# Joining a sparse low-rank expert layer to the attention block in front of it, with its weights split on GpSimd

**Profile.** One profiled execution on the slowest core, in us unless ns is written; L12 is line 12 of the kernel. 1 busy time (PEld: TensorE's weight loads), 2 busy tenths in 40 slices (PEclk: granted clock), 3 DMA queues, 4 the chain that ended last, 5 costly groups with the idle time before them and its releaser, 6 DMA issues. The chain is left out here.

```text
span 1524.8 us, 25454 instructions
## 1 busy us (share of the span) xinstructions
PE 1440.9 (94%) x7696; PEld 1197.1 (79%) x7696; DVE 1020.6 (67%) x2549; ACT 857.6 (56%) x2184; POOL 537.7 (35%) x467
## 2 busy tenths in 40 slices
PE   6999999999999999999979999998799999985898
PEld 4788888888888888888867888887677777763687
DVE  7776667666677666776645333354788888997543
ACT  2766556665566655666543333212798989993110
POOL 5574465644656446563220000023433222101500
PEclk9999999999999999999999999999999999997999
DMA  5010010101101011000021111106445444403000
GB/s 169 10 47 15 28 43 21 34 14 27 41 21 34 14 27 41 21 14 8 8 84 42 63 61 42 55 0 110 98 77 105 77 103 78 84 1 114 8 21 28
DMA packets 37517, 71.98 MB, mean 47 GB/s; under 512 B 4992, under 2 KB 5376, under 8 KB 36864
## 3 DMA queue, kind: packets, MB, share of 16 engines
q1 hardware_dynamic: 29664, 55.35, 11.5%
q0 software_dynamic: 7776, 15.73, 7.2%
HBM read 60.58 MB, written 10.49 MB: 47 GB/s over the span
## 5 line engine op out<-in xcount | busy, mean ns | idle before, releaser
L822 ACT ACTIVATE a_probs<-a_probs,a_least 128x512 f32<-128x512 f32 (+3 forms) x256 | 143.0, 560 | 162.4 <-DVE a_least L683 157.7
L405 POOL TENSOR_TENSOR a_rotated<-a_by_cos,a_by_sin 128x512 f32<-128x512 f32 x80 | 103.7, 1296 | 223.8 <-DVE a_by_sin L706 221.7
L691 DVE TENSOR_TENSOR a_probsT_lo<-ps_out,a_probsT_hi 128x512 fp32r<-128x512 f32 (+3 forms) x256 | 118.6, 484 | 67.2 <-ACT a_probsT_hi L830 66.0
L830 ACT CAST a_probsT_hi<-ps_out 128x512 fp32r<-128x512 f32 (+3 forms) x256 | 101.5, 427 | 91.3 <-PE ps_out L556 90.5
L1774 ACT ACTIVATE a_probs<-a_probs,a_least 128x128 f32<-128x128 f32 (+3 forms) x256 | 142.1, 560 | 3.6 <-issue 1.8
L1658 DVE CUSTOM_DVE_ANT_0 a_probs<-ps_gate,a_causal 128x128 f32<-128x128 f32 (+3 forms) x256 | 117.1, 486 | 29.5 <-PE ps_gate L1508 19.4
L882 ACT ACTIVATE a_probs<-a_probs,a_inverse 128x128 f32<-128x128 f32 (+3 forms) x256 | 123.1, 553 | 9.6 <-DVE a_inverse L724 8.6
L64 PE MATMUL ps_up<-a_wo_hi,a_attended_hi 128*128 128x512 f32 x280 | 114.7, 410 | 6.6 <-DVE a_attended_lo L1738 1.7
L415 POOL TENSOR_TENSOR a_query_lo<-a_rotated,a_query_hi 128x512 fp32r<-128x512 f32 x64 | 82.6, 1291 | 107.6 <-ACT a_query_hi L842 107.6
L683 DVE CUSTOM_DVE_ANT_0 a_probs<-ps_out,a_causal 128x512 f32<-128x512 f32 (+2 forms) x192 | 101.1, 552 | 28.2 <-PE ps_out L66 28.1
L1666 DVE TENSOR_TENSOR a_probsT_lo<-ps_out,a_probsT_hi 128x384 fp32r<-128x384 f32 (+1 forms) x192 | 108.9, 596 | 2.6 <-ACT a_probsT_hi L1783 2.4
(11 more groups left out here) (271 smaller groups left out, 4083.3 us busy)
## 6 DMA issues: line engine op xcount, KB each, us to landing
a_raw<-in_wq SPq DMA_DIRECT2D x36, 256.0 KB, 2.7
a_raw<-in_wo SPq DMA_DIRECT2D x36, 256.0 KB, 2.7
a_stacked_q<-a_spill_q POOLq DMA_DIRECT2D x48, 128.0 KB, 4.6
a_stacked_k<-a_spill_k POOLq DMA_DIRECT2D x24, 256.0 KB, 4.3
f_raw<-in_gate SPq DMA_DIRECT2D x14, 256.0 KB, 2.8
f_raw<-in_up SPq DMA_DIRECT2D x14, 256.0 KB, 3.0
f_raw<-in_down SPq DMA_DIRECT2D x14, 256.0 KB, 3.6
a_raw<-in_wk SPq DMA_DIRECT2D x12, 256.0 KB, 2.8
```

The source lines that it names most:

```text
L405: nc.gpsimd.tensor_tensor(rotated[:], by_cos[:], by_sin[:], ALU.add).then_inc(rotation_added, 1)
L691: nc.vector.tensor_tensor(probsT[1][:, t % 2, 0:w], ps_turn[:, t % 2, 0:w], probsT[0][:, t % 2, 0:w].bitcast(F32), ALU.subtract).then_inc( ...
L822: nc.scalar.activation(tile, tile, ACT.Exp, bias=least[:, slot, i:i + 1], scale=-1.0, accum_out=total[:, slot, i:i + 1]).then_inc(exp_done, 1)
L830: nc.scalar.copy(probsT[0][:, t % 2, 0:w], ps_turn[:, t % 2, 0:w]).then_inc(turned_hi, 1)
```

**Starting point.**

| | before |
|---|---|
| time, median of 3 runs | 1530.74 us (1530.06 to 1533.52) |
| profiled execution, its own time | 1526.56 us |
| profiled execution, span | 1524.8 us |
| mean granted TensorE clock | 0.985 |
| TensorE matmul (PE) busy | 1440.9 us (94%) |
| VectorE (DVE) busy | 1020.6 us (67%) |
| ScalarE (ACT) busy | 857.6 us (56%) |
| GpSimd (POOL) busy | 537.7 us (35%) |

**Reference program.**

```python
# second attention: 32 heads of 16, linear position bias, causal
scores = einsum('bqhd,bkhd->bhqk', q, k) / 4 + alibi        # masked to the past
out = einsum('bhqk,bkhd->bqhd', softmax(scores), v)
x = x + out @ w_out.T + b_out
# expert layer: 64 experts of rank 16, the 16 best of each token
xf = layernorm(x)
scores = xf @ Wr.T                                           # 1024 x 64
top_vals, top_idx = top_k(scores, 16)
G = zeros(1024, 64); G[token, top_idx] = softmax(top_vals)
h = einsum('nd,krd->nkr', xf, A)                             # 1024 x (64*16)
out = einsum('nkr,kdr->nd', h * G[:, :, None], B) * 2
x = x + out
```

**Patch.** The expert layer becomes a class, `Moe`, whose work is appended to each engine's stream in the same block; its tiles take memory and banks that the attention and the earlier layers have done with. The router and down weights are fetched and split into high and low on GpSimd (eighteen operations, each piece once by adding zero and once by subtracting) beside the last chunk; the up weights are split on GpSimd behind the last head's scores. The first sequence's last output projections stand in the last chunk's steps 11 to 13, with its statistics. The layer norm is done in two parts of four tiles. On TensorE the four tiles of the first sequence are turned between the two turns of the last head's result, then their scores are made, then the second sequence's last output products (into four banks), rank 0, and in `Moe.tensor` ranks 1, 2 and 3 ahead of the first output. The order on VectorE and ScalarE follows. The scores go through ScalarE into memory, four tiles at a time, and the expert choice reads them there.

```diff
+KC = KR // P
...
+class Moe:
+
+    def __init__(self, nc, m, ctx, base, ffn, zeros, out):
+        self.nc, self.m, self.zeros, self.out = nc, m, zeros, out
+
+        def at(what, shape, offset, dt=F32):
+            return nc.alloc_sbuf_tensor_at(f"moe_{what}", shape, dt, offset=base + offset)
+
...
+        self.norm = LayerNorm(nc, m, ctx, 3, 6, 2, normal,
+                              [ffn.ps_gate[:, 0, :], ffn.ps_gate[:, 1, :], ffn.ps_out[:, 0, :], ffn.ps_out[:, 1, :],
+                               self.ps_score, self.ps_out, ffn.ps_out[:, 2, :], ffn.ps_out[:, 3, :]])
+
+    def fetch_down(self, sp, which):
+        for c in which:
+            sp.dma_start(self.down_raw[c][:], self.m.dram["down1"][:, c, :]).then_inc(self.down_in[c], 16)
+
+    def sync(self, sp):
+        m = self.m
+        sp.dma_start(self.router_raw[:], m.dram["router"]).then_inc(self.router_in, 16)
+        for i in range(2):
+            sp.wait_ge(self.weights_split, 4 * i + 5)
+            sp.dma_start(self.up_raw[i][:], m.dram["up1"][:, 4 * i:4 * i + 4, :]).then_inc(self.up_in[i], 16)
+        for t in range(NT):
+            sp.wait_ge(self.added, t + 1)
+            sp.dma_start(self.out[t * P:(t + 1) * P, :], m.x[:, t, :]).then_inc(self.stored, 16)
+        sp.wait_ge(self.stored, 16 * NT)
+
+    def split_first(self, pool):
+        nc = self.nc
+
+        def split(number, src, hi, lo, zero):
+            nc.gpsimd.tensor_tensor(hi, src, zero, ALU.add).then_inc(self.weights_hi, 1)
+            pool.wait_ge(self.weights_hi, number + 1)
+            nc.gpsimd.tensor_tensor(lo, src, hi.bitcast(F32), ALU.subtract).then_inc(self.weights_split, 1)
+
+        pool.wait_ge(self.router_in, 16)
+        split(0, self.router_raw[:], self.router[0][:], self.router[1][:],
+              self.zeros[:, 0:DC * EXPERTS].rearrange("p (c n) -> p c n", c=DC))
+        for c in range(DC):
+            pool.wait_ge(self.down_in[c], 16)
+            for half in range(2):
+                at = slice(half * 512, (half + 1) * 512)
+                split(1 + 2 * c + half, self.down_raw[c][:, at], self.down[c][0][:, at], self.down[c][1][:, at], self.zeros[:])
+
...
+    def rank(self, pe, t, chunks):
+        nc, m = self.nc, self.m
+        at = slice(t * P, (t + 1) * P)
+        if t >= 2:
+            pe.wait_ge(self.ranks_gated, 2 * (t - 1))
+        for c in chunks:
+            if t == 0:
+                pe.wait_ge(self.weights_split, 1 + 2 * (c + 1))
+            for half in range(2):
+                last = product(nc, self.ps_rank[t % 2][:, half, :], (m.xT_hi[:, c, at], m.xT_lo[:, c, at]),
+                               [x[:, half * 512:(half + 1) * 512] for x in self.down[c]], c == 0, c == DC - 1)
+        if c == DC - 1:
+            last.then_inc(self.ranks_made, 1)
+
...
+    def out_bank(self, t):
+        return self.ps_score if t in (5, 7) else self.ps_out
+
+    def make_out(self, pe, t):
+        nc = self.nc
+        if t == 5:
+            pe.wait_ge(self.scores_read, 2)
+        else:
+            wait(pe, self.added, t if t < 6 else t - 1)
+        for k in range(KC):
+            if k % 4 == 0:
+                pe.wait_ge(self.turned_split, 2 * t + k // 4 + 1)
+                if t == 0:
+                    pe.wait_ge(self.up_split, k + 4)
+            last = product(nc, self.out_bank(t), [x[:, t % 2, k, :] for x in self.ranksT],
+                           (self.up_hi[:, k, :], self.up_lo[k // 4][:, k % 4, :]), k == 0, k == KC - 1)
+        last.then_inc(self.out_made, 1)
+
+    def tensor(self, pe):
+        every = range(DC)
+        self.rank(pe, 1, every)
+        self.turn(pe, 0)
+        self.rank(pe, 2, every)
+        pe.wait_ge(self.turned_split, 2)
+        self.norm.turn(pe, 1)
+        self.rank(pe, 3, every)
+        self.norm.ready(pe, 1)
+        self.turn(pe, 1)
+        self.make_out(pe, 0)
+        self.make_scores(pe, 1)
+        self.turn(pe, 2)
+        self.rank(pe, 4, every)
+        self.turn_scores(pe, 1)
+        self.make_out(pe, 1)
+        for t in range(2, NT):
+            if t + 1 < NT:
+                self.turn(pe, t + 1)
+            if t + 3 < NT:
+                self.rank(pe, t + 3, every)
+            self.make_out(pe, t)
+
...
+    def vector(self, dve):
+        norm = self.norm
+        norm.shift(dve, 1)
+        self.pick(dve, 1)
+        norm.invert(dve, 1)
+        for t in range(QT, NT):
+            norm.normalise(dve, t)
+        self.split_turned(dve, 0)
+        self.gate_ranks(dve, 1)
+        for t in range(QT, NT):
+            norm.split(dve, t)
+        self.pick(dve, 2)
+        self.gate_ranks(dve, 2)
+        for t in range(NT):
+            if t + 1 < NT:
+                self.split_turned(dve, t + 1)
+            if t + 3 < NT:
+                self.pick(dve, t + 3)
+                self.gate_ranks(dve, t + 3)
+            self.add_out(dve, t)
+
...
+    def scalar(self, act):
+        self.norm.root(act, 1)
+        self.exponent(act, 1)
+        self.round_turned(act, 0)
+        self.norm.round(act, 1)
+        self.exponent(act, 2)
+        for t in range(NT):
+            if t == 1:
+                self.copy_scoresT(act, 1)
+            if t + 1 < NT:
+                self.round_turned(act, t + 1)
+            if t == 1:
+                self.copy_scores(act, 1)
+            if t + 3 < NT:
+                self.exponent(act, t + 3)
+
...
-SIDE1 = {0: "keys", 2: "values", 3: "spread", 4: "out", 6: "query"}
-BACK1 = (3, 5, 6)
...
+SIDE1 = {0: "keys", 2: "values", 3: "spread", 6: "query"}
+OUTS1 = {3: [(0, "back")], 4: [(1, "side")], 5: [(2, "back")], 6: [(3, "back")]}
+LAST_OUTS1 = {11: [(0, "back"), (1, "side")], 12: [(2, "side")], 13: [(3, "back")]}
...
             chunk(c)
         chunk(CHUNKS1 - 1)
+
+        sp.wait_ge(query_out, 2 * 16 * 2 * CHUNKS1)
+        sp.wait_ge(keys_out, 2 * 16 * 2 * CHUNKS1)
+        moe.fetch_down(sp, (0, 1))
+        sp.wait_ge(side_made, side_count(CHUNKS1 - 1, 2))
+        moe.fetch_down(sp, (2, 3))
+        moe.sync(sp)
 
...
             chunk(c)
         chunk(CHUNKS1 - 1)
 
+        pool.wait_ge(score_made, 4 * (UNITS1 - HPC))
+        moe.split_first(pool)
+        pool.wait_ge(piece_split, piece_count(CHUNKS1 - 1, "wo"))
+        pool.wait_ge(score_made, 4 * UNITS1)
+        moe.split_up(pool)
...
+        def make_last_out(t):
+
+            if t == 0:
+                pe.wait_ge(attended_split, 2 * CHUNKS1)
+                pe.wait_ge(piece_split, piece_count(CHUNKS1 - 1, "wo"))
+                pe.wait_ge(side_read, side_count(*last))
+            if t == 3:
+                pe.wait_ge(moe.scores_read, 1)
+            product(nc, last_banks[t], [x[:, t * P:(t + 1) * P] for x in attended], [x[:] for x in wo], True, True).then_inc(last_made, 1)
 
...
         each_chunk(pe, step)
+
+        turn_gathered(*last, *last)
+        moe.norm.turn(pe, 0)
+        turn_result(2 * CHUNKS1 - 1)
+        moe.norm.ready(pe, 0)
+        moe.make_scores(pe, 0)
+        for t in range(3):
+            make_last_out(t)
+        moe.turn_scores(pe, 0)
+        moe.rank(pe, 0, range(DC))
+        make_last_out(3)
+        moe.tensor(pe)
 
...
-                dve.wait_ge(side_read, side_count(CHUNKS1 - 1, 12))
-                dve.wait_ge(back_read, back_count(CHUNKS1 - 1, 14))
-                for t in range(QT):
-                    take_moments(nc, dve, m, 3, t)
+            if isinstance(c, int) and (c, s) == (CHUNKS1 - 1, STEPS1 - 2):
+                moe.norm.shift(dve, 0)
...
+        def add_last_out(t):
+            dve.wait_ge(last_made, t + 1)
+            nc.vector.tensor_tensor(m.x[:, QT + t, :], last_banks[t], m.x[:, QT + t, :], ALU.add).then_inc(last_added, 1)
+            dve.wait_ge(last_added, t + 1)
+            take_moments(nc, dve, m, 3, QT + t)
+
+        moe.norm.invert(dve, 0)
+        for t in range(QT):
+            moe.norm.normalise(dve, t)
+        divide(*last)
+        for t in range(QT):
+            moe.norm.split(dve, t)
+        split_attended(2 * CHUNKS1 - 1, CHUNKS1)
+        for t in range(3):
+            add_last_out(t)
+        moe.pick(dve, 0)
+        moe.gate_ranks(dve, 0)
+        add_last_out(3)
+        moe.vector(dve)
+
...
+            if isinstance(c, int) and (c, s) == (CHUNKS1 - 1, STEPS1 - 2):
+                moe.norm.root(act, 0)
...
+        moe.norm.round(act, 0)
+        round_attended(2 * CHUNKS1 - 1, CHUNKS1)
+        moe.copy_scoresT(act, 0)
+        moe.copy_scores(act, 0)
+        moe.exponent(act, 0)
+        moe.scalar(act)
...
-            ffn0_attention1_phase(nc, m, layers, block, base, ffn, bank_read, reads)
-        moe_phase(nc, m, out)
+            ffn0_attention1_moe_phase(nc, m, layers, block, base, ffn, bank_read, reads, out)
```

More of the change, by code:

```diff
@@ L1159, with ffn0_attention1_moe_phase @@
 KEY_AT = [0, SEQ, 2 * SEQ - P, 3 * SEQ - 3 * P]
-SIDE1 = {0: "keys", 2: "values", 3: "spread", 4: "out", 6: "query"}
-BACK1 = (3, 5, 6)
```

(82 more changed lines are left out.)

353 lines of the change are left out of this document (138 added, 215 removed).

**After the run.** Run time went down by 1.3%.

| | before | after |
|---|---|---|
| time, median | 1530.49 us (1530.06 to 1533.52) | 1511.78 us (1507.32 to 1513.62) |
| ratio, 95% interval | | 0.9869 (0.9844 to 0.9894) |
| profiled execution, own time and span | 1526.56 us, 1524.8 us | 1513.62 us, 1511.6 us |
| TensorE matmul busy | 1440.9 us | 1438.5 us |
| mean granted clock | 0.985 | 0.987 |

The account below looks back on a forecast made before the run. It took two stages nearly bound by TensorE, with idle gaps and a low clock between them. Idle time saved, 15.5 us, and about 3 us of clock sum to 18.5 us, so 1512, taken as 1511 us; range 1503 to 1519 us.

Parts of the forecast that it names:

- 22.5 us idle, of which 7 us stay: Between the last head and the expert layer's end TensorE idles 22.5 us; about 7 us were left idle, giving 15.5 us.
- a wait of rank 3 for the second gating: In the expert layer, rank 3 behind the second gating was counted among the about 7 us left idle.
- The 6.1 us in which the first turn waited for gated ranks: In the expert layer before, this wait stood on the path; two ranks were to run ahead of the first turn.
- A shorter cold stretch returns about 3 us: Around the stage change the granted clock was 0.75 and 0.83; a shorter cold stretch should return about 3 us of clock.
- The eighteen operations beside the last chunk cost little: GpSimd's extra operations run beside the last chunk; one took 1.30 us, the VectorE pair beside it its ordinary 1.15; little charged.
- The rival at 1536 us: Splits slow the last chunk's masks and copies and end late: 10 us lost plus 14 us more; slower was given 0.03.

**Why the prediction was right.**

**The main cause.** The change made the kernel 18.7 us faster (1530.49 to 1511.78 us) because the new order of the work fills TensorE's gaps behind the last head. From the last copy of a head's result to the end (the tail) it took 145.3 us before and 119.4 us after; TensorE's idle time in that stretch fell from 26.1 to 7.6 us. The parts were taken apart on the chip. With the joined block, the weights split early on GpSimd and the first sequence's statistics moved, but the old order behind the last head, the kernel took 1528.61 us, no faster than before (ratio 0.9992, 0.9976 to 1.0008): the tail was 8.1 us shorter, and the last chunk 9.1 us longer. The expert layer's new order, layer norm in two parts and the ranks running ahead of the turns, brought that to 1522.39 us, with a tail of 127.0 us. Filling the last head's chain with the first sequence's tiles and scores brought it to 1510.28 us, with a tail of 118.1 us. The new order has rank 0 start earlier and so leans on the early weights; that order with late weights was not run.

**22.5 us idle, of which 7 us stay.** Right in kind, and the gain was somewhat larger. Up to the last matmul, which is where the prediction counted to, 23.0 us were idle from the last copy on in the kernel before, and 4.4 us stayed: 1.7 us for a low part of the first normalised tiles, 1.3 us for normalisations and twice 0.7 us in the last head's chain. The prediction had also kept a wait of rank 3 for the second gating, which did not show. The 6.1 us in which the first turn waited for gated ranks, named in it, are gone. No row stood behind its 7 us.

**A shorter cold stretch returns about 3 us.** The mechanism is right, the term was too small, and the prediction gave no working for it. In the tail TensorE needs 111.8 us for the work that took 119.2 us, so 7.4 us came back. Of the first 62.7 us of the tail before, the granted clock was 0.81, between the levels of 1.2 and 2.4 GHz; after, it was 0.92 over the first 41.8 us. The stretch before held waits of up to 6.1 us on TensorE.

**The eighteen operations beside the last chunk cost little.** This step held only for the operations that it had looked at, and no term of the sum stood for what else the early weights and the moved statistics cost: the last chunk took 63.9 us instead of 55.0 us, 7.4 us of that as idle time of TensorE. Three things are in the loss, here and in the tail.

- 2 MB of down weights were fetched while the attention read back its last keys. These landed 10.0 us after issue instead of 4.3 us, and TensorE stood still for 3.6 us. With the fetch behind the keys they landed in 4.1 us, the wait was gone, TensorE was idle for 4.1 us less in the chunk, and the chunk took 60.6 us against 63.1 us in the changed kernel run again; the median fell by only 1.6 us, within the intervals. The prediction did not look at transfers at all. The Trainium skill, "DMA: Bandwidth & Descriptors", section "Queues, rings and completion order", says that each transfer engine goes round between the queues that it has work for, a packet at a time; by that rule a load from another queue delays a read-back, and the trace agrees, with 10.0 against 4.3 us.
- GpSimd's splits hold up two kinds of VectorE operations that work on memory (SBUF) alone: those that combine two tiles of it, and the normalisations. The prediction argued from a pair of VectorE operations that kept their 1.15 us beside GpSimd. That pair reads its first operand from PSUM, as the masks and splits of the chunk do, and those indeed cost nothing; nor did the statistics, which read one tile of SBUF and took 0.69 us beside the splits and without them. But the four first normalisations took 5.43 us instead of about 1.9 us, and the gathered result 1.44 instead of 0.42 us. The kernel before had shown this price: its first four normalisations stand beside splits on GpSimd and took 5.34 us, the next four 1.92 us. With no split of the expert layer's weights on GpSimd, and the remainders of these weights left out, the kernel took 1501.23 us against 1508.72 us, 7.5 us less; with the same splits of the up weights only started behind the normalisations it took 1504.27 us. Most of this was in the tail, where TensorE waits for the normalised tiles: the chunk lost only 1.1 us of its 60.6 us by the later start, the tail 3.3 us. The Trainium skill, "SBUF — State Buffer", section "Who interferes with whom", says that VectorE and GpSimd share one pair of ports under an exclusive lock, which a VectorE operation wants if it has two SBUF inputs or runs in a two-port mode, and that operations with at most one SBUF input outside such a mode never meet it. The traces agree for the gathered result, which has two SBUF inputs, and for the statistics and the pair with a PSUM operand, which kept their times. The normalisations read one SBUF tile and two values per row; they alternate one by one with GpSimd operations of 1.3 to 1.5 us, and would fall under that rule in a two-port mode, which no trace here shows.
- 3.6 us of the chunk stayed with the later fetch and without splits (58.6 against 55.0 us). They may belong to the first sequence's statistics, which are new in the chunk; that was not tried alone.

**The number.** 1511 us was predicted and 1511.78 us measured, but by errors that cancel in the traces: a tail that gained 26.0 us instead of 18.5 us, and 8.9 us given back in the last chunk, for which nothing was charged. That the sum came out within 1 us is luck; the direction and the place of the gain are not. A range of 1503 to 1519 us held it. The rival at 1536 us, in which the splits slow the chunk's masks and copies and end so late that TensorE waits for them, did not come about: the last piece of the down weights was split 28 us ahead of rank 0 (1379.6 against 1407.9 us) and the last of the up weights 33 us ahead of the first output (1401.4 against 1434.0 us).

**What to carry to other kernels.**

Before charging nothing for work moved beside a busy stretch, list what that stretch shares with it: for GpSimd, the VectorE operations with two SBUF inputs and the `tensor_scalar` operations from SBUF to SBUF; for a fetch, every transfer that someone waits for in the next 10 us. Look for such a pair elsewhere in the trace that you have: here it stood in the first 25 us. A seam between two stages is worth its idle time and the low clock behind it, but most of that is collected by the order on each engine: here the inputs made ready early and the joined block won 8.1 us in the tail, and the chunk grew by 9.1 us. Work with slack, as the up weights' splits had, belongs where those VectorE operations are not: one wait more gave about 4 us.

**What the runs showed of the hardware.**

- A VectorE `tensor_scalar` on 128x512 in float32, SBUF to SBUF, took 0.54 us alone and 1.36 us each in a row of four beside GpSimd `tensor_tensor` operations of 1.27 us, which themselves grew to 1.33 to 1.45 us. A `tensor_tensor` of 128x256 with two SBUF inputs went from 0.42 to 1.44 us. VectorE operations with an operand in PSUM kept their times (a pair of 128x512 took 1.15 us), and so did statistics over one SBUF tile of 128x512 (0.69 us).
- A read-back of 256 KB from the GpSimd queue went from 4.3 to 10.0 us beside 2 MB whose issue on the SyncE queue began 0.5 us ahead of it, while the 512 KB pieces of those 2 MB took 6.6 us there and 5.0 us when they started later: here the smaller read-backs lost more. A fetch of 128 KB issued behind those 2 MB on the same queue landed after 12.6 us, where it had taken 2.1 us before.
- The same instructions ahead of the last chunk were finished 0.1 to 4.4 us later than in the trace of before, in the seven profiled executions behind it, so spans of two profiles alone would not resolve 0.3% here.
